# Spreading the step decays of a selective scan: 32 transposes, or a small DRAM array with broadcast loads

## What was changed

`pe_decay` and its eight PSUM fills go. For each sequence one transpose turns the 16 columns of step decays (2 tiles x 8 heads) into 16 rows of 128 steps; ScalarE copies them to SBUF, a DMA stores them to an 8 KB array in DRAM, and two loads, one for each tile, read a row of 1,024 values into all 128 partitions (512 KB written each). The scan then reads `step_all` in SBUF in place of a PSUM bank. The new calls and the fills:

```diff
-        def pe_decay(pe, s, c, half):
-            dst, done = fill(pe, "DEC", s, c, half)
-            pe.wait_ge(dt["dA"], s + 1)
-            for h in range(4):
-                ins = pe.transpose(dst[:, h * P:(h + 1) * P],
-                                   dec[s][:, 0, c, 4 * half + h:4 * half + h + 1].broadcast_to([P, P]), ident)
-            ins.then_inc(done, 1)
+        def pe_step_rows(pe, s):
+            dst, done = fill(pe, "DA", s)
+            pe.wait_ge(dt["dA"], s + 1)
+            pe.transpose(dst[0:TC, 0:P], dec[s][:, 0, :, :].rearrange("p c h -> p (c h)"), ident).then_inc(done, 1)
+
+        def act_step_rows(a, s):
+            src, done = filled(a, "DA", s)
+            a.activation(step_rows[s][0:TC, :], src[0:TC, 0:P], ACT.Copy).then_inc(done, 1)
+
+        def sp_line(sp, s):
+            emptied(sp, "DA", s)
+            sp.dma_start(lines[s].rearrange("c (h t) -> (c h) t", h=NH), step_rows[s][0:TC, :]).then_inc(s_line, 16)
+
+        def sp_decay(sp, s, c):
+            if s:
+                for half in range(2):
+                    sp.wait_ge(scanned[c][half], s)
+            sp.wait_ge(s_line, 16 * (s + 1))
+            sp.dma_start(step_all[c][:, :], lines[s][c:c + 1, :].broadcast_to([P, NH * P])).then_inc(s_dec[c], 16)
 
         def dve_scan(v, s, c, half):
-            src, done = filled(v, "DEC", s, c, half)
+            v.wait_ge(s_dec[c], 16 * (s + 1))
             v.wait_ge(ident4_set, 1)
...
-            v.tensor_tensor_scan(decay[c][half][:, :], src[:, :], ident4, 0.0, ALU.mult, ALU.add).then_inc(done, 1)
+            v.tensor_tensor_scan(decay[c][half][:, :], step_all[c][:, half * 4 * P:(half + 1) * 4 * P], ident4, 0.0,
+                                 ALU.mult, ALU.add).then_inc(scanned[c][half], 1)
```

The lists of TensorE, ScalarE, VectorE and GpSimd are reordered throughout, and the uses of the PSUM banks are dealt out anew. The parts of the TensorE list around the recurrences of sequence 0 and 1:

```diff
             pe_pair(pe, 0, 'G', 0)
-            pe_decay(pe, 0, 1, 0)
-            pe_decay(pe, 0, 1, 1)
-            pe_decay(pe, 0, 0, 1)
-            pe_decay(pe, 0, 0, 0)
+            pe_pair(pe, 0, 'G', 1)
+            pe_turn(pe, 3)
             pe_sums(pe, 0)
...
+            pe_step_rows(pe, 1)
+            pe_ms(pe, 0, 1)
             pe_out(pe, 0, 1)
-            pe_ms(pe, 0, 1)
             pe_pair(pe, 1, 'G', 1)
+            pe_sums(pe, 1)
             pe_bc(pe, 1)
+            pe_turn(pe, 4)
             pe_px(pe, 1, 1)
             pe_px(pe, 1, 0)
-            pe_sums(pe, 1)
-            pe_decay(pe, 1, 0, 1)
-            pe_decay(pe, 1, 1, 1)
-            pe_turn(pe, 4)
-            pe_decay(pe, 1, 0, 0)
-            pe_state(pe, 1)
-            pe_decay(pe, 1, 1, 0)
+            pe_first(pe, 2, 0)
             pe_first(pe, 2, 2)
             pe_first(pe, 2, 1)
-            pe_first(pe, 2, 0)
+            pe_state(pe, 1)
```

In the VectorE list the scans of sequence 0 come later, behind all taps of its convolution and `dve_xdt(0, 0)`, and the step sizes of sequence 1 (`dve_dt_step(1, n)`) stand ahead of most taps of sequence 1:

```diff
             dve_xt_lo(v, 3)
+            dve_xdt(v, 0, 0)
+            dve_scan(v, 0, 0, 1)
+            dve_scan(v, 0, 0, 0)
+            dve_dt_raw(v, 1)
+            dve_dt_abs(v, 1)
+            matrix(v, 0, 0, 0)
+            dve_scan(v, 0, 1, 0)
+            dve_dt_step(v, 1, 0)
             dve_scan(v, 0, 1, 1)
```

More of the change, by code:

```diff
@@ L91 @@
 PSUM_FILLS = [
[14 rows of a table removed]
[14 rows of a table added]
+    [],
 ]
@@ L117, with macaron @@
                                                        (W_G + 2, NWT))]
-def macaron(nc, x, ident_in, wa, params, wg, bout, wb, win, consts, wout, out):
+def macaron(nc, x, ident_in, wa, params, wg, bout, wb, win, consts, wout, lines, out):
     ctx = ExitStack()
@@ L193, in macaron @@
         decay = [[sb(f"decay{c}{h}", 4 * P) for h in range(2)] for c in range(TPS)]
+        step_rows = [sb(f"step_rows{s}", P) for s in range(NSEQ)]
+        step_all = [sb(f"step_all{c}", NH * P) for c in range(TPS)]
         M = [sb(f"M{c}", NH * P) for c in range(TPS)]
@@ L240, in macaron @@
         s_wi = [sem(f"wi_in{n}") for n in range(len(WI_LOADS))]
+        s_line = sem("step_lines_out")
+        s_dec = [sem(f"decays_in{c}") for c in range(TPS)]
+        scanned = [[sem(f"scanned{c}{h}") for h in range(2)] for c in range(TPS)]
         s_wo, s_prm, s_id, s_cst, s_bo, s_wg, s_out = (sem(n) for n in (
@@ L804, in matrix @@
             emptied(eng, "SB", s)
-            emptied(eng, "DEC", s, c, half)
+            eng.wait_ge(scanned[c][half], s + 1)
             if s:
@@ L1031, in _ @@
             sp_wo(sp)
+            sp_line(sp, 0)
+            sp_decay(sp, 0, 0)
+            sp_decay(sp, 0, 1)
+            sp_line(sp, 1)
+            sp_decay(sp, 1, 0)
+            sp_decay(sp, 1, 1)
             sp_store(sp, 0)
@@ L1039, in _ @@
         def _(pe):
-            for n in range(0, 27):
+            for n in range(0, 21):
                 pe_warm(pe, n)
             pe_turn(pe, 0)
-            for n in range(27, 40):
+            for n in range(21, 40):
                 pe_warm(pe, n)
@@ L1049, in _ @@
             pe_first(pe, 0, 2)
+            pe_first(pe, 1, 1)
+            pe_first(pe, 1, 0)
             pe_first(pe, 0, 3)
-            pe_first(pe, 1, 1)
+            pe_second(pe, 0, 1, 0)
             pe_second(pe, 0, 0, 0)
             pe_second(pe, 0, 0, 1)
-            pe_first(pe, 1, 0)
-            pe_second(pe, 0, 1, 0)
             pe_second(pe, 0, 1, 1)
+            pe_second(pe, 0, 0, 2)
+            pe_second(pe, 0, 0, 3)
             pe_second(pe, 0, 1, 2)
-            pe_second(pe, 0, 0, 2)
             pe_second(pe, 0, 1, 3)
-            pe_second(pe, 0, 0, 3)
             pe_first(pe, 1, 2)
             pe_first(pe, 1, 3)
+            pe_turn(pe, 2)
             pe_second(pe, 1, 1, 0)
-            pe_turn(pe, 2)
             pe_second(pe, 1, 0, 0)
-            pe_second(pe, 1, 1, 1)
             pe_bcdt(pe, 0)
@@ L1071, in _ @@
             pe_second(pe, 1, 0, 2)
+            pe_second(pe, 1, 1, 1)
+            pe_pair(pe, 0, 'X', 1)
             pe_second(pe, 1, 0, 3)
@@ L1087, in _ @@
-            pe_pair(pe, 1, 'X', 0)
-            pe_pair(pe, 1, 'X', 1)
             pe_px(pe, 0, 1)
             pe_dt(pe, 1)
-            pe_cpt(pe, 0)
+            pe_pair(pe, 1, 'X', 0)
             pe_state(pe, 0)
             pe_y(pe, 0, 0)
+            pe_cpt(pe, 0)
             pe_pair(pe, 1, 'G', 0)
             pe_y(pe, 0, 1)
+            pe_pair(pe, 1, 'X', 1)
+            pe_ms(pe, 0, 0)
             pe_out(pe, 0, 0)
-            pe_ms(pe, 0, 0)
+            pe_step_rows(pe, 1)
+            pe_ms(pe, 0, 1)
@@ L1112, in _ @@
             pe_first(pe, 2, 1)
-            pe_first(pe, 2, 0)
+            pe_state(pe, 1)
+            pe_y(pe, 1, 0)
             pe_cpt(pe, 1)
-            pe_y(pe, 1, 0)
             pe_first(pe, 2, 3)
             pe_y(pe, 1, 1)
+            pe_second(pe, 2, 0, 0)
             pe_out(pe, 1, 0)
             pe_ms(pe, 1, 0)
-            pe_second(pe, 2, 0, 0)
             pe_out(pe, 1, 1)
             pe_ms(pe, 1, 1)
-            pe_second(pe, 2, 0, 2)
             pe_second(pe, 2, 0, 1)
-            pe_second(pe, 2, 0, 3)
@@ L1126, in _ @@
-            pe_second(pe, 2, 1, 2)
-            pe_second(pe, 2, 1, 3)
-            pe_turn(pe, 5)
             pe_second(pe, 2, 1, 0)
             pe_second(pe, 2, 1, 1)
+            pe_second(pe, 2, 1, 2)
+            pe_second(pe, 2, 0, 2)
+            pe_turn(pe, 5)
+            pe_second(pe, 2, 0, 3)
+            pe_second(pe, 2, 1, 3)
             pe_first(pe, 3, 0)
+            pe_first(pe, 3, 1)
             pe_first(pe, 3, 2)
-            pe_first(pe, 3, 1)
-            pe_first(pe, 3, 3)
@@ L1135, in _ @@
             pe_second(pe, 3, 1, 0)
             pe_second(pe, 3, 0, 0)
+            pe_first(pe, 3, 3)
             pe_second(pe, 3, 0, 1)
-            pe_second(pe, 3, 1, 1)
             pe_second(pe, 3, 1, 2)
             pe_second(pe, 3, 0, 2)
+            pe_second(pe, 3, 1, 1)
             pe_second(pe, 3, 0, 3)
@@ L1145, in _ @@
         def _(a):
-            act_warm(a)
             act_ident4(a)
@@ L1150, in _ @@
             act_wa_hi(a, 1)
+            act_warm(a)
+            act_wa_hi(a, 2)
             act_hidden(a, 0, 0)
-            act_wa_hi(a, 2)
+            act_hidden_hi(a, 0, 0)
             act_wa_hi(a, 3)
-            act_hidden_hi(a, 0, 0)
+            act_xt_hi(a, 1)
             act_gate_rows(a)
-            act_xt_hi(a, 1)
             act_hidden(a, 0, 1)
@@ L1160, in _ @@
             act_wb_hi(a, 1)
+            act_hidden(a, 0, 2)
             act_hidden_hi(a, 0, 1)
-            act_hidden(a, 0, 2)
+            act_wb_hi(a, 2)
             act_hidden_hi(a, 0, 2)
-            act_wb_hi(a, 2)
             act_hidden(a, 0, 3)
-            act_wi_hi(a, 0)
             act_wb_hi(a, 3)
@@ L1169, in _ @@
             act_hidden(a, 1, 0)
+            act_wi_hi(a, 0)
             act_hidden_hi(a, 1, 0)
             act_wi_hi(a, 1)
+            act_wi_hi(a, 2)
             act_hidden(a, 1, 1)
-            act_wi_hi(a, 2)
+            act_clip(a)
+            act_hidden_hi(a, 1, 1)
             act_wi_hi(a, 3)
-            act_clip(a)
             act_hidden(a, 1, 2)
-            act_hidden_hi(a, 1, 1)
```

(215 more changed lines are left out.)

7 lines of the change are left out of this document (2 added, 5 removed), and 26 rows, old and new, of the table PSUM_FILLS.

## The program it belongs to

```python
x = x + 0.5 * ffn(layernorm(x))      # x: (16, 256, 256); gate picks expert 0 (gelu) or 1 (relu), 256 -> 512 -> 256
x = x + mamba(layernorm(x))
x = x + 0.5 * ffn(layernorm(x))      # same weights

# mamba: 8 heads of 64, state 16
zxbcdt = einsum('bld,di->bli', x, W_in)          # gate 512 | xBC 544 | dt 8
xBC = silu(causal_conv4(xBC) + conv_b)
dt = softplus(dt + dt_bias); dA = exp(dt * -exp(A_log))
for t: h = h * dA[t] + (dt[t] * x[t])[..., None] * B[t]; y[t] = h . C[t]
y = (y + D_skip * x) * silu(gate)
out = (y * rsqrt(mean(y * y) + eps) * norm_w) @ W_out
```

## Baseline

| what | value |
|---|---|
| median of 3 runs | 107.27 us (106.51 to 108.33) |
| profiled execution, its own time | 108.08 us |
| its span, slowest core (core 2) | 106.3 us (cores: 104.0 to 106.3) |
| PE busy | 98.6 us, 93% |
| DVE busy | 80.5 us, 76% |
| ACT busy | 63.3 us, 60% |
| POOL busy | 39.8 us, 37% |

### Profiler output for the unedited kernel

One profiled execution on the slowest core, in us unless ns is written; L12 is line 12 of the kernel. 1 busy time (PEld: TensorE's weight loads), 2 busy tenths in 40 slices (PEclk: granted clock), 3 DMA queues, 4 the chain that ended last, 5 costly groups with the idle time before them and its releaser, 6 DMA issues.

```text
span 106.3 us, 2202 instructions; the slowest of 8 cores (104.0 to 106.3 us)
## 1 busy us (share of the span) xinstructions
PE 98.6 (93%) x772; PEld 89.3 (84%) x772; DVE 80.5 (76%) x204; ACT 63.3 (60%) x126; POOL 39.8 (37%) x52
## 2 busy tenths in 40 slices
PE   5997999999666999999999998999999999999990
PEld 4786889999556999989988686979968999999990
DVE  0429699959977179999999979899996573853651
ACT  5223899979914460499986754759698400158600
POOL 6200200788092400197994435286504622000000
PEclk9999999999998599999999999999999999999999
DMA  2399999100000000000000000000000000000112
GB/s 69 108 263 340 309 269 321 68 0 0 3 0 9 0 0 0 0 0 6 0 0 0 0 6 3 0 0 0 3 6 0 0 0 0 0 6 0 49 49 99
DMA packets 3040, 5.28 MB, mean 50 GB/s; under 512 B 467, under 2 KB 1747, under 8 KB 3030
## 3 DMA queue, kind: packets, MB, share of 16 engines
q1 hardware_dynamic: 3030, 5.15, 15.8%
HBM read 4.62 MB, written 0.52 MB: 48 GB/s over the span
## 4 chain that ended last, share of the span: by engine, by line
PE 77%; DVE 15%; issue 4%; POOL 1%; ACT 1%; DVEq 0%; POOLq 0%
PE bank L264 46%; PE bank L282 5%; PE bank L941 5%; PE bank L891 4%; PE bank L781 4%; PE bank L435 3%; DVE acc L614 3%; DVE xn L423 3%; DVE hid_lo L510 2%; PE bank L818 2%; DVE X L558 2%; PE bank L887 2%; PE bank L529 2%; PE bank L766 1%; DVE gprod L465 1%
## 5 line engine op out<-in xcount | busy, mean ns | idle before, releaser
L264 PE MATMUL bank<-xt_hi,wa_hi 128*128 128x256 f32 x64 | 17.0, 287 | 1.7 <-DVE X L558 1.0
L264 PE MATMUL bank<-wb_hi,hid_hi 128*128 128x256 f32 x64 | 18.4, 287 | 0.0
L264 PE MATMUL bank<-wb_hi,hid_lo 128*128 128x256 f32 x64 | 18.2, 284 | 0.0
L264 PE MATMUL bank<-wb_lo,hid_hi 128*128 128x256 f32 x64 | 18.1, 283 | 0.0
L497 ACT ACTIVATE hidf<-bank,prm 128x256 f32<-128x256 f32 x32 | 13.4, 472 | 7.5 <-PE bank L264 6.8
L264 PE MATMUL bank<-xt_hi,wa_lo 128*128 128x256 f32 x64 | 16.5, 279 | 0.0
L614 DVE SCALAR_TENSOR_TENSOR acc<-bank,prm,acc 128x255 f32<-128x255 f32 (+5 forms) x30 | 13.4, 467 | 1.4 <-ACT acc L598 1.3
L264 PEld LDWEIGHTS bank<-xt_hi,wa_hi 128*128 128x128 f32 x64 | 12.0, 188 | 2.6 <-DVE X L558 1.2
L510 DVE TENSOR_TENSOR hid_lo<-hidf,hid_hi 128x512 fp32r<-128x512 f32 x14 | 10.7, 775 | 4.5 <-ACT hid_hi L504 4.4
L264 PE MATMUL bank<-xt_lo,wa_hi 128*128 128x256 f32 x64 | 12.7, 279 | 0.0
L393 POOL TENSOR_TENSOR rstd<-veps,mhalf 128x2 f32<-128x2 f32 x6 | 4.2, 697 | 22.6 <-DVE veps L387 22.6
(11 more groups left out here) (129 smaller groups left out, 231.9 us busy)
## 6 DMA issues: line engine op xcount, KB each, us to landing
stage_ab<-in_wa SPq DMA_DIRECT2D x4, 256.0 KB, 5.4
stage_ab<-in_wb SPq DMA_DIRECT2D x2, 512.0 KB, 6.8
stage_io<-in_win SPq DMA_DIRECT2D x1, 640.0 KB, 9.1
X<-in_x SPq DMA_DIRECT2D x4, 128.0 KB, 3.7
stage_io<-in_win SPq DMA_DIRECT2D x2, 256.0 KB, 9.6
stage_io<-in_wout SPq DMA_DIRECT2D x1, 512.0 KB, 10.3
out<-X SPq DMA_DIRECT2D x4, 128.0 KB, 1.7
cst<-in_cst SPq DMA_DIRECT2D x1, 192.5 KB, 8.9
```

The costliest lines, as they stand in the source:

```text
L264: ins = pe.matmul(dst, lhs(a, k), rhs(b, k), start=begin and n == 0, stop=end and n == len(passes) - 1)
```

## Timing with the edit

New time over old: 1.051, so slower.

| | before | after |
|---|---|---|
| median, same chip | 107.76 us (4 runs) | 112.51 us (4 runs) |
| ratio | 1 | 1.051, 95% interval 1.037 to 1.065 |
| profiled execution, span of its slowest core | 108.08 us, 106.3 us | 112.12 us, 110.3 us |
| granted clock of the cores | 0.981 to 1.000 | 0.938 to 0.976 |

The account below looks back on a forecast made before the run. The prediction took TensorE to set the end, with VectorE as full from 45.6 to 56.0 us: 107.3 - 3.7 (transposes) + 2 (VectorE's stand) - 1 (first FFN and clock) = 104.6 us, range 102.6 to 107.4.

Parts of the forecast that it names:

- Thirty-two transposes, 3.9 us of the chain, leave TensorE.: Step-decay transposes on TensorE's chain, 3.90 us; two replacements take about 0.1 us each, so TensorE loses 3.7 us.
- The scans stay on VectorE as they are.: In the stretch from 45.6 to 56.0 us, VectorE is as full as TensorE and keeps the scans; no change priced.
- The path takes 5 to 6 us, and VectorE stands at its first scan for 2 us.: From dA to scan: store 2 us, load 3 to 4 us; VectorE's estimated 2 us stand is added to the time.
- TensorE has 12 us of other work and need not wait.: Between step rows and first product with the matrices, TensorE has about 12 us of other work, so no wait.
- The new order of the first FFN brings 1 us.: In the first FFN, a shorter stretch of partly idle TensorE and less clock fall behind it together save 1 us.
- The clock was counted only as a gain.: Behind the first FFN's idle stretch, the fall to clock 0.72, costing 1.7 us, may shrink; part of the 1 us.
- The way to the other side: Loads take 7 us on quiet queues, VectorE stands at both sequences' scans, second FFN's norm 3 us later: 108.5 us or more.

## Review

### Why the forecast missed

**The main cause.** The scan, one VectorE instruction with two inputs, now reads both from SBUF, and it collides with GpSimd, which reads SBUF at the same time for the matrix products and others. Scans went from 1.21 to 1.64 us on average, the worst to 2.40 us, the matrix products on GpSimd from 1.35 to 1.73 us, and `cp`, behind which TensorE's state product waits, took 1.31 us where it takes 0.40 alone (all on the slowest core). TensorE ran short of work in both recurrences (7.55 us idle from 40 to 80 us, 0.65 before), and its clock fell from 2.4 to 1.2 GHz behind each shortage, which cost up to 5.2 us more on the slowest core. With the scans reading a PSUM bank instead, and stores and loads untouched, the time went from 112.51 to 108.33 us and the ratio to the kernel before from 1.051 (1.037 to 1.065) to 0.998 (0.996 to 1.000); the idle time fell to 4.8 us and the cost of the clock to 1.8 us. The idle time that was left comes from the new order and ate what the change had won.

The forecast was 104.6 us, 2.5% faster; measured was 5% slower. Point by point:

- *Thirty-two transposes, 3.9 us of the chain, leave TensorE.* Right: they are gone, and the two in their place cost 0.12 and 0.28 us of the chain.
- *The scans stay on VectorE as they are.* This is the step that failed. The forecast carried them over at their old duration because the instruction is the same, and never asked what the move of one input from PSUM to SBUF does beside a busy GpSimd. It was priced at nothing, and it is the whole difference between 1.051 and 0.998. It is not the whole miss: the forecast stood at 0.975, and without the collision the change still gains nothing (see below).
- *The path takes 5 to 6 us, and VectorE stands at its first scan for 2 us.* The loads took 5.4 to 7.2 us where 3 to 4 was estimated, yet VectorE stood for only 0.58 and 0.81 us, since its list had other work. With the collision taken away, loading at the start as well gave nothing (0.998 and 0.997). With the collision present, loading at the start took the time from 112.51 to 111.37 us and the ratio from 1.051 to 1.0265. A late load put the first scan of sequence 1 inside a GpSimd call on five of eight cores (2.37 to 2.81 us in place of 1.22); how much each part is worth stays open.
- *TensorE has 12 us of other work and need not wait.* Wrong: the work ran out 2.46 us before GpSimd had released the state product, and two waits for ScalarE ahead of that took 1.8 us more. With the scans reading PSUM the 2.46 us became 1.12 us, so 1.3 us of it is the collision's.
- *The new order of the first FFN brings 1 us.* Right in kind, too small: on the slowest cores 1.66 us of idle time and 1.7 us of clock, 3.4 us. On the five cores of the kernel before whose clock had not fallen there, only the idle time could be won.
- *The clock was counted only as a gain.* It was the amplifier of the loss: 42 useless transposes, added to the changed kernel where TensorE stood idle, took the time from 112.51 to 110.61 us and the ratio from 1.051 to 1.020. The Trainium skill describes in "TensorE: Matmul & The Clock Gate", section "HAM oscillation — how this bites in real kernels", how waits between bursts of matmuls bring the clock back to the half rate again and again; the trace agrees in kind, with a granted clock of 0.50 for 3 us behind a wait of 2.46 us and for 6 us behind one of 1.26 us.
- *The way to the other side: loads of 7 us make VectorE stand, 108.5 us or more.* The loads did take up to 7.2 us, and the time was over 108.5 us, but not for that reason: VectorE's wait for them was 1.4 us in all, and the same loads with scans from PSUM gave 108.33 us, no slower than before. The 108.5 us was stated without the sum that gives it.

Why doesn't the change gain even with the collision removed? With the tiles loaded at the start and the scans reading PSUM, so with neither collision nor wait for loads, the ratio is 0.997, though TensorE has 3.7 us less to do. The new order gives the time back: VectorE makes the step sizes and most of the convolution of sequence 1 before the norm of the second FFN, and TensorE stands ahead of that norm; in sequence 0 it waits 2.9 us for ScalarE; in all it is idle for 4.8 us from 40 to 80 us, beside 0.65 us before; and on five cores the clock still fell once. With the old transposes put back into the new order, where no scan collides and nothing waits for a load, the ratio was 1.010, with 4.5 us idle in the same stretch. The slowest core of these two kernels also began its first product late, at 11.07 and 11.41 us (11.63 us with scans from PSUM and the loads as they are), where the cores before began at 8.46 to 10.05; whether the new order, with 21 warm-up products ahead of the first turn in place of 27, has a part in that wasn't tried. The new path in the old order, with a ratio of 1.147 and VectorE standing for 11.4 us, shows that the path can't do without a new order. Not tried: the new path with an order that has the norm of the second FFN earlier, or with the matrix products moved away from the scans.

### What to carry to other kernels

When an operand moves from PSUM to SBUF, count the SBUF inputs of each VectorE instruction that reads it and look at what GpSimd does in that stretch; an instruction that costs the same alone may take twice as long beside it, on both engines. Work taken off the engine that bounds a kernel counts only if that engine stays fed: where several engines are nearly full in the same stretch, a microsecond lost on a helper comes back as idle time and then once more as clock. A path through DRAM of 6 to 7 us can be hidden by reordering, and has to be, since an engine that runs its list in order stands for all of it.

### What was new about the hardware

- A scan of 128 x 512 with both inputs in SBUF takes 1.20 us alone and up to 2.40 us beside GpSimd (2.81 us on another core); with one input in PSUM all eight took 1.21 us beside the same work. The other way round, a GpSimd product of 128 x 128 took 1.31 us in place of 0.40, and one of 128 x 512 2.05 us in place of 1.30.
- A load that spreads 4 KB of DRAM over 128 partitions (512 KB written) took 5.4 to 7.2 us on the slowest core and 3.8 to 7.4 us over all eight, with otherwise quiet queues and two of them in flight at a time; the 8 KB store ahead took 1.4 us.
- The clock fell to 1.2 GHz behind a gap of 2.46 us in one place, and behind one of 1.26 us in another, where TensorE worked for 0.74 us from 68 to 70 us.
- Adding 42 transposes with no use, in the gaps, shortened a kernel from 112.51 to 110.61 us (1.7%; 3% by the ratios to the kernel before on each chip).
